# Where the partial sums of the last attention layer's denominators are added

## The chip, the cores and the metric

The kernel runs on the eight cores of one Trainium2 chip. Every core holds one image of the batch of eight and computes all four layers on it; the cores exchange nothing. The metric is the device time of the slowest core, in microseconds, as the median of several runs.

## The reference

Four attention layers follow one another on x of 8 x 256 x 32 x 32, that is 1024 pixels of 256 channels per image. The last of them, which the change touches, is the attention with eight heads of 32 channels:

```python
tokens = x.reshape(B, C, N).transpose(0, 2, 1)
qkv = (tokens @ w_proj + b_proj).reshape(B, N, NUM_HEADS, 3 * HEAD_DIM)
q, k, v = jnp.split(qkv, 3, axis=-1)
attn = jnp.einsum('bihd,bjhd->bijh', q, k) * SCALE
attn = jax.nn.softmax(attn, axis=2)
res = jnp.einsum('bijh,bjhd->bihd', attn, v).reshape(B, N, NUM_HEADS * HEAD_DIM)
out = res @ w_out + b_out + tokens
```

The softmax runs over the keys j, so every head and query needs a denominator: the sum of 1024 exponentials over j.

## The kernel before

Everything is fp32. The first three layers each have one head and end about 250 us into the span; they are not touched.

The last layer works in four blocks, numbered n = 0 to 3: a group of four heads (0 and 1, then the other group) by a half of the queries (512). A block has eight steps, one for each tile of 128 keys; s = 0 to 31 counts the steps over all blocks and jt = s mod 8 inside one. In a step, TensorE computes the scores of 128 keys by 512 queries for each of the four heads (`score3`, line 672), ScalarE takes their exponentials out of PSUM (`exp3`, line 910) into one of three SBUF buffers of 128 x 2048 (`probs3`, in turn), and TensorE multiplies the buffer with the values (`weigh3`, line 681). The buffers are made of other tensors, so the profile calls them h, probs and probs.

The denominators are sums over keys, thus over partitions and over the eight tiles. The tiles of steps jt = 0 to 6 are added up elementwise in SBUF by six adds at jt = 1 to 6 (the first adds tiles 0 and 1): `sums3`, line 337. Two buffers `sum3` serve the blocks in turn, called sum and raw in the profile. Then `denominators` (lines 698 to 710) sums over partitions with matmuls against ones: eight matmuls from `sum3` (line 706) and eight from the last tile, jt = 7 (line 709).

Until now each add is cut by columns. POOL takes columns 0 to cut(s), VectorE the rest. The cut is at 1900, 1600 and 1300 columns in blocks 0, 1 and 2, and at 768 from step 21 on (`WIDE_FROM`), when VectorE has no more maxima to take.

Each engine has its own instruction order, written out by hand, and semaphores between them:

- `exp3(s)` refills the buffer of step s - 3 and waits until that has been weighed and added (lines 896 to 905): for the add of s - 3; for a jt of 0, for the add after it; for a jt of 7, for the denominators instead.
- `sums3(s)` waits for all four exponentials of step s and for the add before.
- `denominators(n - 1)` stands in TensorE's order in step jt = 1 of block n, before the scores of heads 2 and 3 of that step; those of block 3 come at the very end. Up to step 20 it stands behind the weighing of the step before, from step 21 on ahead of it.
- ScalarE copies the denominators to SBUF (`copy_denominators`, line 923) between the exponentials of heads 1 and 2 of step jt = 1, and the unnormalised heads at jt = 0 (line 916).
- VectorE turns and inverts the denominators at jt = 2 to 5 (lines 1208, 1216, 1218) and multiplies with the heads at jt = 5 (line 1221).
- The exponentials need a row maximum for each head and query. Up to step 19 TensorE also computes scores for the coming blocks (`row_max3`, line 641), three sets a step at first and then two, and VectorE reduces them (line 1189). When a block's 16 are there VectorE negates them (`negate`, line 1197), TensorE turns them into rows at jt = 4 (`turn_max3`, line 651), ScalarE copies them (line 894) and SyncE's queue puts them beside the queries.
- VectorE's part of the add of step s - 1 stands in its order at step s between these, before any third maximum.
- At the end the output projection (`project`, line 694) and the last additions (line 1226) follow the final denominators and weighing.

Of the kernel before, what the change touches and what calls it, by code (L numbers as in the profile page):

```python
# [21 lines left out]
ALU = mybir.AluOpType  # L22
# [8 lines left out]
NT = N // P  # L31
CH = 512
# [6 lines left out]
HG = P // D  # L39
# [11 lines left out]
PB3 = 3  # L51
# [1 line left out]
STEP_MAX = PAIRS // NT  # L53
LEAD = 4
MAX_FIRST = 4
CUT = (1900, 1600, 1300)
CUT_AFTER = 768
HALF = HG // 2
DEN_AT = 1
DIVIDE_AT = 2  # L60
# [25 lines left out]
def build(nc, x, consts, small_dram, w_gn, w2, w3, out):  # L86
    ctx = ExitStack()
    with ctx:
# [3 lines left out]
        def sem(name):  # L92
            return ctx.enter_context(nc.semaphore(name))

        def sems(name, n):
            return [sem(f"{name}{i}") for i in range(n)]
# [7 lines left out]
        h = sb("h", [P, CT, N])  # L104
# [44 lines left out]
        t_row, row_max, full_max, bias, den, rden = (sb(n, [P, NT]) for n in ("t_row", "row_max", "full_max", "bias", "den", "rden"))  # L149
# [9 lines left out]
        probs3 = [h.rearrange("p t n -> p (t n)"), probs[:, 0:2, :].rearrange("p b n -> p (b n)"), sb("probs3", [P, HG * CH])]  # L159
        probs3 = [b.rearrange("p (h n) -> p h n", h=HG) for b in probs3]  # L160
        sum3 = [sb("sum3", [P, HG * CH]), raw23[:, 0:HG * CH]]
# [34 lines left out]
        max3_made, max3_done, neg_done, rows_made, rows_done = (sem(n) for n in ("max3_made", "max3_done", "neg_done", "rows_made", "rows_done"))  # L196
        rows_placed = sems("rows_placed", BLK)
        ring3_full, ring3_free, pv3_made, pv3_copied = sem("ring3_full"), sem("ring3_free"), sem("pv3_made"), sem("pv3_copied")
        sum3_done = sems("sum3_done", 2)
        inverted, heads_div, proj_made, out_done, stored = (sem(n) for n in ("inverted", "heads_div", "proj_made", "out_done", "stored"))  # L200

        def tile(t):
# [2 lines left out]
        def chunk(ch):  # L205
            return slice(ch * CH, (ch + 1) * CH)
# [66 lines left out]
        def ring(*use):  # L273
            n = RING.index(use)
            return n, banks[:, RING_BANK[n], :]
# [6 lines left out]
        def sums_before(s):  # L282

            return s // NT * (NT - 2) + min(s % NT, NT - 2)
# [11 lines left out]
        WIDE_FROM = MAXIMA_OVER + 1  # L296
# [22 lines left out]
        def rows_copied(n):  # L319
            return (ring3_free, ring("rows", n, 0)[0] + 1) if n else (rows_done, 1)  # L320

        def cut(s):
            return CUT_AFTER if s >= WIDE_FROM else CUT[s // NT]

        def sums3(eng, tt, s, by):

            n, jt = s // NT, s % NT
            at = slice(0, cut(s)) if by == 0 else slice(cut(s), HG * CH)
            eng.wait_ge(ring3_free, ring("score", s, HG - 1)[0] + 1)
            if jt == 1 and n >= 2:  # L330
                eng.wait_ge(ring3_full, ring("den", n - 2, 0)[0] + 1)
            if jt > 1:
                eng.wait_ge(sum3_done[by], sums_before(s) - 1)  # L333
                if cut(s) != cut(s - 1):
                    eng.wait_ge(sum3_done[1 - by], sums_before(s) - 1)  # L335
            step, before = (probs3[k % PB3].rearrange("p h n -> p (h n)")[:, at] for k in (s, s - 1))
            tt(sum3[n % 2][:, at], before if jt == 1 else sum3[n % 2][:, at], step, ALU.add).then_inc(sum3_done[by], 1)  # L337

        def stack(eng, n, of_group, done):

# [49 lines left out]
        def _(pe):  # L390
# [307 lines left out]
            def denominators(n):  # L698

                use, dst = ring("den", n, 0)  # L700
                pe.wait_ge(ring3_free, ring_before(use))
                last = n * NT + NT - 1
                for by in range(2):
                    pe.wait_ge(sum3_done[by], sums_before(last))
                for hd in range(HG):
                    mm(dst[D * hd:D * (hd + 1), :], ones[:, :], sum3[n % 2][:, chunk(hd)], start=True, stop=False)  # L706
                pe.wait_ge(ring3_free, ring("score", last, HG - 1)[0] + 1)
                for hd in range(HG):
                    ins = mm(dst[D * hd:D * (hd + 1), :], ones[:, :], probs3[last % PB3][:, hd, :], start=False, stop=True)  # L709
                ins.then_inc(ring3_full, 1)  # L710
# [19 lines left out]
            for s in range(STEPS3):  # L730
                n, jt = s // NT, s % NT
# [36 lines left out]
        def _(act):  # L768
# [127 lines left out]
            def exp3(s, heads_of_step):  # L896
                if s >= PB3 and heads_of_step[0] == 0:
                    before = s - PB3
                    act.wait_ge(pv3_made, before + 1)
                    if before % NT == NT - 1:  # L900
                        act.wait_ge(ring3_full, ring("den", before // NT, 0)[0] + 1)
                    else:
                        for by in range(2):
                            act.wait_ge(sum3_done[by], sums_before(before if before % NT else before + 1))
                if s == PB3 - 1:
                    act.wait_ge(unit_lo, qk_before(len(UNITS)))
                for hd in heads_of_step:
                    use, src = ring("score", s, hd)
                    act.wait_ge(ring3_full, use + 1)  # L909
                    run(probs3[s % PB3][:, hd, :], src, ACT.Exp, scale=SCALE_D).then_inc(ring3_free, 1)  # L910
# [22 lines left out]
            for s in range(STEPS3):  # L933
                n, jt = s // NT, s % NT
# [11 lines left out]
        @block.gpsimd  # L946
        def _(pool):
            tt = nc.gpsimd.tensor_tensor

            pool.wait_ge(set_for_pool, 1)  # L950
            pool.wait_ge(small_loaded, DMA)
            for l in range(2):
                tt(bq_wide[:, l, :, :], ones[:, 0:1].unsqueeze(2).to_broadcast([P, CT, P]), col(l, "bq").unsqueeze(2).to_broadcast([P, CT, P]),
                   ALU.mult).then_inc(bq_wide_set, 1)

            def attend(l):
                for it in range(NT):
                    pool.wait_ge(exp_done[l], it + 1)
                    tt(rden[:, it:it + 1], den[:, it:it + 1], neg_one[:, :], ALU.pow).then_inc(rden_done[l], 1)  # L959
                    pool.wait_ge(rden_done[l], it + 1)  # L960
                    tt(probs[:, it % PB, :], probs[:, it % PB, :], rden[:, it:it + 1].to_broadcast([P, N]), ALU.mult).then_inc(p_done[l], 1)  # L961

            for l in range(3):
                if l < 2:
                    pool.wait_ge(ve_made[l], 1)
                    tt(rstd[:, :], ve[:, :], neg_half[:, :], ALU.pow).then_inc(rstd_made[l], 1)
                if l == 0:
                    pool.wait_ge(w2_loaded, DMA)
                    tt(gamma_wv, raw_v2, col(2, "gamma").to_broadcast([P, CT * C]), ALU.mult).then_inc(gamma_done, 1)
                attend(l)  # L970

            def place_ones(g):

                pool.wait_ge(acc_made[2], CT * (g + 1))
                nc.gpsimd.memset(stacks[g][1][ST:ST + 1, :, :].bitcast(F32), 1.0).then_inc(ones_placed, 1)
                pool.wait_ge(ones_placed, g + 1)

            def unit_low(n):
                kind, g, at = UNITS[n]
                if kind == "v":  # L980
                    return
                hi, lo = qk3[g]["qk".index(kind)]
                pool.wait_ge(unit_full, qk_before(n) + 1)
                tt(lo[:, chunk(at)], unit_whole(qk_before(n)), hi[:, chunk(at)].bitcast(F32), ALU.subtract).then_inc(unit_lo, 1)

            place_ones(0)
            for n in range(BESIDE):
                unit_low(n)

            pool.wait_ge(hi_done[3], CT + 1)  # L990
            tt(h_lo[:, 0, chunk(1)], xa[:, 0, chunk(1)], h_hi[:, 0, chunk(1)].bitcast(F32), ALU.subtract).then_inc(lo_done[3], 1)
            for n in range(BESIDE, len(UNITS)):
                unit_low(n)
                if UNITS[n] == ("q", 0, 1):
                    stack(pool, POOL_STACK, range(POOL_HEADS), pool_stacked)
            pool.wait_ge(unit_lo, qk_before(len(UNITS)))
            for g in range(1, NG):
                place_ones(g)
            for s in range(STEPS3):
                if 0 < s % NT < NT - 1:  # L1000
                    sums3(pool, tt, s, 0)


        @block.vector
        def _(dve):
            tt, ts, stt = nc.vector.tensor_tensor, nc.vector.tensor_scalar, nc.vector.scalar_tensor_tensor
# [237 lines left out]
            for s in range(STEPS3):  # L1244
                n, jt = s // NT, s % NT
                maxima = list(maxima_by(s))
                for c in maxima[0:1]:
                    row_max3(c)
                if n and 0 <= jt - DIVIDE_AT < DIVIDE_PARTS:
                    divide_heads(n - 1, jt - DIVIDE_AT)  # L1250
                for c in maxima[1:2]:
                    row_max3(c)
                if 0 < (s - 1) % NT < NT - 1:
                    sums3(dve, tt, s - 1, 1)
                for c in maxima[2:]:
                    row_max3(c)
            add_projection(0, range(1))
# [55 lines left out]
```

## Time and profile before

| | us |
|---|---|
| median of 3 runs | 413.68 |
| lowest, highest run | 412.12, 414.2 |
| profiled execution: span of core 7, the slowest | 411.5 |
| spans of all cores | 400.5 to 411.5 |
| busy: TensorE, VectorE, ScalarE, POOL | 361.5, 279.0, 175.0, 166.3 |

The span runs from the first to the last instruction of the core. PE is TensorE, PEld its weight loads, DVE is VectorE, ACT is ScalarE, POOL is GpSimd. The profile records no time of the profiled execution other than its spans.

A row of the timeline gives start, duration, engine, line of the kernel, operation, what it writes and reads, and a count where rows of a kind are merged; the brackets hold how long the engine was idle just before and who released it. A VectorE or POOL row's duration includes time in which the instruction had begun but could not proceed.

### The profile page before, as it was taken

The page shows a single profiled execution, that of the slowest core. Times are in us where ns is not written, and L with a number is a line of the kernel's source. Part 1 is how long each engine was busy: PE and PEld are TensorE (multiplying, and loading weights), DVE is VectorE, ACT ScalarE, POOL GpSimd, SP SyncE. Part 2 cuts the span into 40 slices and gives each one's busy share as a digit, 9 for nine tenths or more (in the row PEclk, how much of TensorE's full clock was granted, in tenths as well). Part 3 has the DMA queues.
Part 4 walks back from the last instruction along what each step waited for, and adds up shares of the span by engine and source line. Part 5 has one row for each costly group of instructions (what it writes and reads, how often), then busy time and mean ns, then how long its engine had stood idle before and what let it go on. Part 6 is the DMA issues. An engine that isn't in the chain of part 4 may idle for free. (4 is left out here: it accounts for less than half of the span.)

```text
span 411.5 us, 4772 instructions; the slowest of 8 cores (400.5 to 411.5 us)
## 1 busy us (share of the span) xinstructions
PE 361.5 (88%) x1824; PEld 243.4 (59%) x1824; DVE 279.0 (68%) x357; ACT 175.0 (43%) x305; POOL 166.3 (40%) x98
## 2 busy tenths in 40 slices
PE   0799999997999999978999997897799779799966
PEld 0689787886887788766875574544344334333322
DVE  1646697426567954569536656779967996994974
ACT  1332554203336532358440144355445545567820
POOL 1102464000045630049442053459724960665950
PEclk9989999988899999986999999689859989999999
DMA  7900000000000000000003233660000000000002
GB/s 150 310 9 1 0 2 1 2 0 0 2 0 0 2 2 0 0 2 0 0 2 94 60 73 82 153 157 1 1 2 0 2 0 0 2 2 2 0 25 76
DMA packets 6342, 12.48 MB, mean 30 GB/s; under 512 B 2064, under 2 KB 2192, under 8 KB 6320
## 3 DMA queue, kind: packets, MB, share of 16 engines
q1 hardware_dynamic: 5840, 11.64, 10.7%
q0 software_dynamic: 192, 0.39, 0.4%
q8 instruction: 14, 0.23, 0.2%
q10 hardware_dynamic: 288, 0.15, 0.2%
q14 instruction: 8, 0.07, 0.1%
HBM read 4.80 MB, written 1.05 MB: 14 GB/s over the span
## 5 line engine op out<-in xcount | busy, mean ns | idle before, releaser
L1189 DVE TENSOR_REDUCE head_max<-banks 128x1 f32<-128x1024 f32 x48 | 57.2, 1214 | 17.5 <-PE banks L641 17.2
L396 PE MATMUL banks<-turned,v_hi 128*128 128x512 f32 x192 | 62.8, 409 | 0.0
L910 ACT ACTIVATE probs<-banks 128x512 f32<-128x512 f32 x84 | 46.2, 604 | 33.9 <-PE banks L672 23.3
L672 PE MATMUL banks<-turned 97*128 97x512 f32 x128 | 53.4, 472 | 2.8 <-ACT probs L910 2.5
L672 PEld LDWEIGHTS banks<-turned 97*128 97x128 f32 x128 | 25.7, 206 | 41.5 <-issue 15.1
L959 POOL TENSOR_TENSOR rden<-den,neg_one 128x1 f32<-128x1 f32 x24 | 13.0, 540 | 91.7 <-ACT probs L812 91.6
L961 POOL TENSOR_TENSOR probs<-probs,rden 128x1024 f32<-128x1024 f32 x24 | 45.4, 1894 | 1.9
L641 PE MATMUL banks<-turned 96*128 96x512 f32 x96 | 35.7, 460 | 11.0 <-DVE head_max L1189 11.0
L396 PEld LDWEIGHTS banks<-turned,v_hi 128*128 128x128 f32 x192 | 35.1, 192 | 9.1 <-issue 2.9
L1105 DVE TENSOR_TENSOR turned<-banks,turned 128x512 fp32r<-128x512 f32 x48 | 31.0, 684 | 13.7 <-ACT turned L818 13.7
L812 ACT ACTIVATE probs<-banks,bias 128x1024 f32<-128x1024 f32 x24 | 26.8, 1117 | 29.7 <-DVE bias L1098 25.4
L396 PE MATMUL banks<-turned,v_lo 128*128 128x512 f32 x96 | 38.2, 398 | 0.0
L818 ACT ACTIVATE turned<-banks 128x512 fp32r<-128x512 f32 x48 | 26.6, 596 | 24.1 <-PE banks L518 24.1
L1094 DVE TENSOR_REDUCE row_max<-banks 128x1 f32<-128x1024 f32 x24 | 29.3, 1219 | 8.4 <-PE banks L396 6.6
L1201 DVE TENSOR_REDUCE half_max<-banks 128x1 f32<-128x512 f32 x32 | 21.0, 687 | 17.4 <-PE banks L625 17.4
L910 ACT ACTIVATE h<-banks 128x512 f32<-128x512 f32 x44 | 24.6, 601 | 16.5 <-PE banks L672 11.9
L641 PEld LDWEIGHTS banks<-turned 96*128 96x128 f32 x96 | 20.6, 224 | 18.3 <-DVE head_max L1189 14.3
L518 PE MATMUL banks<-ident_mean,probs 128*128 128x128 f32 x192 | 27.7, 289 | 3.0 <-DVE turned L1105 3.0
L518 PEld LDWEIGHTS banks<-ident_mean,probs 128*128 128x128 f32 x192 | 22.9, 148 | 10.0 <-issue 7.2
L681 PE MATMUL banks<-probs,raw 128*32 128x512 f32 x168 | 26.4, 705 | 0.0
L1110 DVE SCALAR_TENSOR_TENSOR xa<-banks,o_b,xa 128x512 f32<-128x512 f32 x12 | 9.0, 750 | 25.3 <-PE banks L396 25.3
L396 PE MATMUL banks<-h_hi,u_hi 128*128 128x512 f32 x64 | 25.9, 404 | 0.0
(167 smaller groups left out, 697.1 us busy)
## 6 DMA issues: line engine op xcount, KB each, us to landing
raw<-in_w SPq DMA_DIRECT2D x4, 512.0 KB, 10.9
turned<-u_lo SPq DMA_DIRECT2D x24, 64.0 KB, 2.0
turned<-v_lo SPq DMA_DIRECT2D x12, 128.0 KB, 2.3
turned<-v_hi SPq DMA_DIRECT2D x12, 128.0 KB, 2.4
turned<-u_hi SPq DMA_DIRECT2D x18, 64.0 KB, 2.0
xa<-in_x SPq DMA_DIRECT2D x4, 256.0 KB, 5.8
out<-xa SPq DMA_DIRECT2D x4, 256.0 KB, 2.5
raw<-in_w SPq DMA_DIRECT2D x1, 768.0 KB, 11.8
```

Of the source, the lines that this page charges most:

```text
L396: ins = mm(dst, lhs[i], rhs[j], start=first and n == 0, stop=last and n == 2)
L518: ins = nc.tensor.transpose(turn_bank(half)[:, j, :], probs[:, it % PB, tile(half * TCH + j)], ident)
L641: ins = mm(banks[:, MAX_BANK + 2 * (c % 2) + half, :], stacks[g][0][0:ST, hd, tile(it)], stacks[g][1][0:ST, hd, chunk(half)], start=True, ...
L672: mm(dst, stacks[g][1][0:ST + 1, hd, tile(jt)], stacks[g][0][0:ST + 1, hd, chunk(ch)], start=True, stop=True).then_inc(ring3_full, 1)
L681: ins = mm(banks[D * hd:D * (hd + 1), 3, :], v3[:, jt, (n // NCH * HG + hd) * D:(n // NCH * HG + hd + 1) * D], probs3[s % PB3][:, hd, :], ...
L812: run(probs[:, it % PB, :], pair(2 * (it % 2)), ACT.Exp, bias=bias[:, it:it + 1], scale=SCALE_C if l < 2 else 1.0, accum_out=den[:, it:it ...
L818: run(turned_half(0, it, half), turn_bank(half), ACT.Copy).then_inc(turned_hi[l], 1)
L910: run(probs3[s % PB3][:, hd, :], src, ACT.Exp, scale=SCALE_D).then_inc(ring3_free, 1)
L961: tt(probs[:, it % PB, :], probs[:, it % PB, :], rden[:, it:it + 1].to_broadcast([P, N]), ALU.mult).then_inc(p_done[l], 1)
L1094: link(nc.vector.tensor_reduce(row_max[:, at], pair(2 * (it % 2)), AX_X, ALU.max))
L1105: tt(turned_half(1, it, half), turn_bank(half), turned_half(0, it, half).bitcast(F32), ALU.subtract).then_inc(turned_lo[l], 1)
L1189: nc.vector.tensor_reduce(head_max[:, c // PAIRS, c % PAIRS:c % PAIRS + 1], max_banks(c), AX_X, ALU.max).then_inc(max3_done, 1)
```

## The change

The constants CUT and CUT_AFTER go, and so does VectorE's part of every add. POOL adds all 2048 columns of each of the 24 adds. One semaphore takes the place of two; the add now waits only for POOL's own add before it, and TensorE and ScalarE wait for one semaphore.

```diff
-CUT = (1900, 1600, 1300)
-CUT_AFTER = 768
...
-        sum3_done = sems("sum3_done", 2)
+        sum3_done = sem("sum3_done")
...
-        def cut(s):
-            return CUT_AFTER if s >= WIDE_FROM else CUT[s // NT]
-
-        def sums3(eng, tt, s, by):
+        def sums3(s):
 
             n, jt = s // NT, s % NT
-            at = slice(0, cut(s)) if by == 0 else slice(cut(s), HG * CH)
-            eng.wait_ge(ring3_free, ring("score", s, HG - 1)[0] + 1)
+            nc.gpsimd.wait_ge(ring3_free, ring("score", s, HG - 1)[0] + 1)
             if jt == 1 and n >= 2:
-                eng.wait_ge(ring3_full, ring("den", n - 2, 0)[0] + 1)
+                nc.gpsimd.wait_ge(ring3_full, ring("den", n - 2, 0)[0] + 1)
             if jt > 1:
-                eng.wait_ge(sum3_done[by], sums_before(s) - 1)
-                if cut(s) != cut(s - 1):
-                    eng.wait_ge(sum3_done[1 - by], sums_before(s) - 1)
-            step, before = (probs3[k % PB3].rearrange("p h n -> p (h n)")[:, at] for k in (s, s - 1))
-            tt(sum3[n % 2][:, at], before if jt == 1 else sum3[n % 2][:, at], step, ALU.add).then_inc(sum3_done[by], 1)
+                nc.gpsimd.wait_ge(sum3_done, sums_before(s) - 1)
+            step, before = (probs3[k % PB3].rearrange("p h n -> p (h n)") for k in (s, s - 1))
+            nc.gpsimd.tensor_tensor(sum3[n % 2][:, :], before if jt == 1 else sum3[n % 2][:, :], step, ALU.add).then_inc(sum3_done, 1)
...
-                for by in range(2):
-                    pe.wait_ge(sum3_done[by], sums_before(last))
+                pe.wait_ge(sum3_done, sums_before(last))
...
-                        for by in range(2):
-                            act.wait_ge(sum3_done[by], sums_before(before if before % NT else before + 1))
+                        act.wait_ge(sum3_done, sums_before(before if before % NT else before + 1))
...
-                    sums3(pool, tt, s, 0)
+                    sums3(s)
...
-                if 0 < (s - 1) % NT < NT - 1:
-                    sums3(dve, tt, s - 1, 1)
```

## Rows read from the trace of the kernel before

**Rows 1.** Head of the page: the slowest core's span, and all cores' spans.

```profile
span 411.5 us, 4772 instructions; the slowest of 8 cores (400.5 to 411.5 us)
```

**Rows 2.** Stretches of core 7: length, busy time by engine, TensorE's granted clock, DMA.

```profile
272.20:313.80 41.60, 35.74 (x183) 17.09 (x183) 34.40 (x27) 20.33 (x36) 25.55 (x6) 0.84 0.07 17
313.80:350.70 36.90, 31.40 (x177) 14.87 (x176) 33.58 (x28) 19.33 (x36) 22.22 (x7) 0.91 0.00 1
350.70:379.80 29.10, 25.71 (x155) 10.06 (x154) 23.35 (x18) 18.37 (x36) 17.97 (x6) 0.94 0.01 2
379.80:398.80 19.00, 14.67 (x74) 5.32 (x73) 18.28 (x10) 12.12 (x24) 16.80 (x6) 1.00 0.00 0
```

**Rows 3.** Timeline of VectorE, core 7: adds (L337), negation (L1197), division (L1221).

```profile
282.35 3.32 DVE L1197 TENSOR_SCALAR bq_wide<-head_max 128x512 f32<-128x512 f32 x1
...
292.57 4.17 DVE L337 TENSOR_TENSOR sum<-sum,probs 128x148 f32<-128x148 f32 x1
...
330.60 0.68 DVE L1221 TENSOR_TENSOR raw<-probs,rden 128x512 f32<-128x512 f32 x1
...
379.78 1.49 DVE L337 TENSOR_TENSOR raw<-h,probs 128x1280 f32<-128x1280 f32 x1 [1.04 <-ACT probs L910]
...
395.78 2.91 DVE L337 TENSOR_TENSOR raw<-raw,h 128x1280 f32<-128x1280 f32 x1
```

**Rows 4.** Timeline of ScalarE, core 7: exponentials of steps 7 and 9.

```profile
296.92 0.60 ACT L910 ACTIVATE probs<-banks 128x512 f32<-128x512 f32 x1 [1.58 <-DVE sum L337]
...
308.85 1.08 ACT L910 ACTIVATE h<-banks 128x512 f32<-128x512 f32 x2
```

**Rows 5.** Timeline of TensorE, core 7: rows turned, maxima, weighing (L681), denominators.

```profile
285.73 1.08 PE L651 MATMUL banks<-ident_mean,bq_wide 128*32 128x128 f32 x32 [1.67 <-DVE bq_wide L1197]
...
297.93 1.22 PE L641 MATMUL banks<-turned 96*128 96x512 f32 x2 [3.00 <-DVE head_max L1189]
...
310.07 1.04 PE L706 MATMUL banks<-sum,ones 128*32 128x512 f32 x8
...
313.96 1.07 PE L681 MATMUL banks<-h,raw 128*32 128x512 f32 x8
...
317.04 1.06 PE L681 MATMUL banks<-probs,raw 128*32 128x512 f32 x8
...
375.41 1.06 PE L706 MATMUL banks<-sum,ones 128*32 128x512 f32 x8 [0.42 <-ACT h L910]
...
385.60 1.06 PE L681 MATMUL banks<-h,raw 128*32 128x512 f32 x8
...
387.72 1.06 PE L681 MATMUL banks<-probs,raw 128*32 128x512 f32 x8
...
398.83 1.34 PE L706 MATMUL banks<-raw,ones 128*32 128x512 f32 x8 [4.09 <-DVE raw L337]
```

**Rows 6.** Short stretches of core 7, columns as in rows 2.

```profile
286.70:290.40 3.70, 3.70 (x16) 1.29 (x12) 3.70 (x4) 1.79 (x3) 3.07 (x1) 0.54 0.02 2
...
297.00:306.40 9.40, 8.47 (x27) 3.72 (x27) 7.91 (x7) 3.41 (x6) 3.93 (x1) 0.50 0.01 2
...
398.80:402.50 3.70, 3.67 (x21) 1.16 (x24) 1.12 (x2) 0.00 (x0) 0.00 (x0) 0.59 0.19 71
```

**Rows 7.** Timeline of POOL, core 7: six of its 24 adds, all in line 337.

```profile
272.23 4.26 POOL L337 TENSOR_TENSOR sum<-h,probs 128x1900 f32<-128x1900 f32 x1 [7.51 <-ACT probs L910]
...
281.15 4.23 POOL L337 TENSOR_TENSOR sum<-sum,h 128x1900 f32<-128x1900 f32 x1
...
292.34 4.23 POOL L337 TENSOR_TENSOR sum<-sum,probs 128x1900 f32<-128x1900 f32 x1 [2.57 <-ACT probs L910]
...
313.81 3.62 POOL L337 TENSOR_TENSOR raw<-probs,h 128x1600 f32<-128x1600 f32 x1 [12.88 <-ACT h L910]
...
353.80 2.94 POOL L337 TENSOR_TENSOR sum<-sum,h 128x1300 f32<-128x1300 f32 x1
...
379.82 3.14 POOL L337 TENSOR_TENSOR raw<-h,probs 128x768 f32<-128x768 f32 x1 [4.51 <-ACT probs L910]
```

## The prediction

> **What bounds the kernel now.** I read the cores first: the time is the slowest core's, core 7, 11 us behind the fastest, and all run the same program [rows 1]. Then the stretches of core 7. Block n of the last layer is taken from the first POOL add of the block to the first of the next: 41.6, 36.9 and 29.1 us; the last one lasts 19.0 us up to the final denominators, and a tail of 12.7 us follows to the span's end [rows 1, 2]. In the first two TensorE is busy 35.7 of 41.6 us and 31.4 of 36.9, VectorE 34.4 and 33.6; no engine is full, so waits decide.
>
> The waits are of one kind. An add of the denominators cannot begin on either engine before the four exponentials of its step are there, and ScalarE may not refill one of the three buffers before the add that reads it is over: exp3(s) waits for the add of s-3 (for s-3 = 0 mod 8 of the add after it, for s-3 = 7 mod 8 of the denominators). The slower of the two halves counts. VectorE's half is small, 148 columns in block 0, yet one took 4.17 us: it began at 292.57 and was over 0.2 us after POOL's add, which ran from 292.34 for 4.23. ScalarE, which needed it, came free at 296.92, TensorE's next maximum at 297.93 after 3.00 us of nothing [rows 3 to 5, 7]. Then TensorE ran 9.4 us at a granted clock of 0.50, the 1.2 GHz level [rows 6]. So VectorE's adds, which look cheap, wait for the whole POOL add beside them, and all VectorE work behind them, the maxima, waits too.
>
> In the last block the same exclusion costs something else. The two halves take turns: VectorE's 1280 columns take 1.49 us when it has its turn at once, 2.91 beside a POOL add; POOL's 768 columns took 3.14 us [rows 3, 7], though by its longer adds they should be 1.8. One add of both halves comes every 3.1 us: from the first POOL add at 379.82 to VectorE's last end at 395.78 + 2.91 = 398.69 are 18.9 us for six [rows 3, 7]. The final denominators start right then, at 398.83, after TensorE has stood 4.09 us [rows 5]. There the adds are the bound.
>
> The Trainium skill (SBUF — State Buffer, section on the shared port pair) says that of a VectorE operation with two SBUF inputs and a GpSimd operation reading SBUF the second to come is blocked for the whole instruction; the rows of 4.17 and 2.91 us agree.
>
> **The change, part by part.** *The price of a POOL add.* 1300 columns took 2.94 us, 1900 took 4.23 [rows 7]: 2.15 ns a column. 2048 are 148 more than 1900, so 4.23 + 0.32 = 4.55 us. Between adds that nothing holds up I read about 0.12 us, so the spacing is 4.67 and a block's six adds take 5 x 4.67 + 4.55 = 27.9 us, if POOL never waits. Bounds: 4.4, if the rows hold some waiting on VectorE, to 4.75, if the copy with other buffers is as the 1600-column ones (3.62 us, 2.26 ns a column): 27.0 to 29.2 a block.
>
> By the Trainium skill (GPSIMD Engine Reference, section on elementwise cycle accounting) a 2048-column fp32 add takes 4497 ns on GpSimd and 2293 on VectorE; the sum would be some 0.3 us a block smaller by it. It also speaks against putting the whole on POOL; the 1.49 us of 1280 columns, 1.16 ns each, agree that VectorE is nearly twice as fast.
>
> *The ring that this makes.* The six adds of a block begin after the exponentials of its step 1. These need the last add of the block before: for blocks 1 and 2 the denominators (TensorE, from 310.07) to the next POOL add at 313.81 are 3.7 us; for block 3, with another order of TensorE's work, from 375.41 to 379.82 are 4.4 us [rows 5, 7]. With 0.1 us of waking, no block can be shorter than 27.9 + 3.8 = 31.7 us (32.4 for block 2). Within a block I step it through, from its first add at 0: adds end at 4.6, 9.2, 13.9, 18.6, 23.2, 27.9; exponentials of step 3 wait until 4.6, step 4 follows at 7, steps 5 and 6 stand at 10 and 14, step 7 waits until 18.6, the next block's 0 until 23.2, its 1 until 27.9. The exponentials are always there before POOL's turn.
>
> *Block 0* of core 7. Its first two adds come at the pace of the steps as now. Adds 1 to 4 stand at 272.2, 276.9, 281.6, 286.2, so add 4 ends at 290.8 and not, as VectorE's does, at 296.74. The negation (line 1197) waited 3.32 us for POOL's third add, which ended at 285.38 [rows 3, 7]; that now ends near 286.2, so the maxima's rows and step 5 come 0.8 us later: the exponentials of 5, over at 292.3 now by the POOL add that they release at 292.34, end at 293.1, of 6 3.2 later at 296.3. Step 7 no longer stands 3.00 us nor runs at half clock: at the 3.1 to 3.3 us a step that full clock gives (313.96 to 317.04 from weighing to weighing [rows 5]), 7 ends at 299.5, 8 at 302.7; the sixth add ends at 302.4. Then 4.9 us to the first add of block 1 (308.85, when the exponentials of step 9 start, to 313.81 [rows 4, 7]): 307.7 for 313.8, so -6.1. Ends: 272.2 + 27.9 + 3.8 = 303.9, the ring's own limit (-9.9), and no gain, if the half clock only moves there (0). I take -6.0, as the steps give it.
>
> *Block 1*: now 36.9; it takes 31.8, as TensorE at full clock has 28 us of work there (31.4 busy; a mean clock of 0.91 [rows 2] is 18% of the 36.9 us at half rate, 6.6 us, which would be 3.3): -5.1. Bounds 31.2 to 34: -5.7 to -2.9. *Block 2*: now 29.1, with VectorE's halves; then 32.4: +3.3 (bounds +2.4 to +4.6). *Block 3*: 18.9 become 27.9 + 0.1: +9.1 (+8.2 to +10.3). What was hidden here is nothing: POOL's adds end the chain. Steps 30 and 31 are done long before.
>
> *The clock.* In blocks 2 and 3 without maxima a step costs TensorE 2.1 us (385.60 to 387.72 [rows 5]); at a 4.67 us pace it idles 2.6 of them. After 3.00 us idle it fell to 0.50; after 1.67 us idle before 285.73 it was at 0.54 over 286.7 to 290.4 [rows 5, 6]. So a fall is likely but not sure. At 0.50 the denominators, weighing and scores before block 3's first add take some 2.8 us more; with a chance of about a third, +1.0 (0 to 2.8). Before the final denominators TensorE will have idled 7 us, not 4.09. The tail now ran at 0.59 for its first 3.7 us [rows 6]; I add 1.0 (0 to 2) for a longer stretch at the low level. The tail's work is otherwise the same.
>
> *On VectorE*, 24 adds go. Its maxima get free, which is what blocks 0 and 1 gain; in block 3 it has nothing else to do, so it gains nothing. One wait between the two engines, where the cut changed, goes too; it lies inside block 2's 29.1. No DMA and no matmul changes.
>
> **The sum.** -6.0 - 5.1 + 3.3 + 9.1 + 1.0 + 1.0 = +3.3 us on the 411.5 us span. The median of the runs, 413.68, is 2.2 above that span, for what lies around it and for the spread of runs; with the same surroundings: 413.68 + 3.3 = 417.0. All cores share the ring after block 0, so the one that enters block 1 last remains the slowest.
>
> **The rivals.**
> *Not slower* (0.30): block 0 and the clock are kinder. The ring's limit is firm from block 1 on: 31.8 + 32.4 + 28.0 against 36.9 + 29.1 + 18.9 are +7.3. If TensorE's clock stays at 1.00 throughout, +2.0 of my sum go: 415.0. If block 0 also runs at the ring's limit, -9.9, the sum is -2.6: 411.1. The deciding point is whether block 0 gives back 7.3 or more. For it: the stall of step 7 was VectorE's alone; against: steps 5 and 6 come too late for POOL to run unbroken, by the steps above.
> *The port* (0.10): VectorE's division (line 1221, two SBUF inputs, 0.68 us at 330.60 with POOL idle [rows 3]) and the negation now meet a POOL that is busy 27.9 of 31.8 us, with longer adds. Each can wait 4.6 us with the maxima, and so TensorE, behind it. I count it nothing, since at step 5, where the division comes, exponentials are 2 us ahead of POOL; if that cover is not there, 3.9 us less 2 in blocks 1 and 2: +4, 421. The Trainium skill (SBUF — State Buffer, shared port pair) would have the wait as long as the instruction in front; the negation's 3.32 us agree.
> *Block 0 gives nothing* (0.07): the low clock after the negation's longer wait holds TensorE through steps 5 to 8: -1 in place of -6, so 422.
> *The forecast* has 0.53: 415.8 to 419.5.
>
> **The range.** 411.8 to 421.5 leaves out about 1 in 10 on each side. Faster by over 0.5% (about what a measurement of this kernel can tell from no change), under 411.6: 0.08. Within: 0.28, most of the first rival. Slower, above 415.75: 0.64.
>
> **What would show it.** POOL's adds at 4.5 to 4.7 us, back to back in all blocks; the first add of blocks 1, 2, 3 at 307.7, 339.5 and 372 to 373; the final denominators near 401, after 7 us of idle TensorE; no exponential waiting for VectorE, all for POOL; VectorE's line 1221 up to 4.6 us long. It is wrong if an add takes under 4.3 us, if block 1 stays above 34 us (TensorE or maxima bound it), or if block 0 is under 33 us.

## The result and the profile after

The changed kernel took 419.61 us as the median of four runs (415.49 to 419.67), the kernel before 413.27 in the same comparison: 1.0149 times as long, 95% interval 1.0081 to 1.0217. Run again beside the experiments it took 419.04 us, 1.0083 times as long (1.0049 to 1.0116). By the two intervals it is slower by 0.5 to 2.2%. The forecast was 417.0 with a range from 411.8 to 421.5.

The profiled execution of the changed kernel is its fastest run, 415.49 us, with a span of 413.7 on the slowest core. That is why its span is only 2.2 us above that of before. Line numbers shift: the adds are line 329 now, exponentials 900, weighing 673, denominators 697 and 700, maxima 1179, negation 1187, division 1211.

The stretches of core 7 (length, busy time of TensorE, its weight loads, VectorE, ScalarE and POOL, granted clock, DMA), cut at the first add of each block as in [rows 2]:

```profile
271.80:305.20 33.40, 29.77 (x183) 15.05 (x183) 26.58 (x21) 19.92 (x36) 27.43 (x7) 1.00 0.13 30
305.20:337.50 32.30, 29.48 (x177) 13.76 (x176) 24.30 (x22) 18.84 (x36) 27.68 (x6) 1.00 0.01 1
337.50:372.50 35.00, 30.03 (x156) 11.13 (x154) 15.93 (x14) 18.34 (x36) 27.61 (x7) 0.80 0.01 1
372.50:400.70 28.20, 16.18 (x74) 5.87 (x76) 1.03 (x2) 12.10 (x24) 27.33 (x6) 0.82 0.02 9
400.70:413.70 13.00, 9.29 (x34) 2.94 (x34) 4.63 (x7) 0.60 (x1) 0.00 (x0) 0.79 0.16 61
```

Against [rows 2]: 41.6 became 33.4, 36.9 became 32.3, 29.1 became 35.0, and the 19.0 of the last block 28.2. The clock went from 0.84 and 0.91 up to 1.00 in the first two, and from 0.94 and 1.00 down to 0.80 and 0.82 in the last two.

The timeline of POOL, core 7 of the changed kernel. Here are adds that answer to [rows 7], one more that was held up, and a pair of which one was:

```profile
271.83 4.58 POOL L329 TENSOR_TENSOR sum<-h,probs 128x2048 f32<-128x2048 f32 x1 [6.01 <-ACT probs L900]
276.56 4.56 POOL L329 TENSOR_TENSOR sum<-sum,probs 128x2048 f32<-128x2048 f32 x1
...
291.19 4.58 POOL L329 TENSOR_TENSOR sum<-sum,probs 128x2048 f32<-128x2048 f32 x1 [0.68 <-ACT probs L900]
...
305.19 4.58 POOL L329 TENSOR_TENSOR raw<-probs,h 128x2048 f32<-128x2048 f32 x1 [4.68 <-ACT h L900]
...
319.36 4.84 POOL L329 TENSOR_TENSOR raw<-raw,h 128x2048 f32<-128x2048 f32 x1
...
337.51 4.57 POOL L329 TENSOR_TENSOR sum<-probs 128x2048 f32<-128x2048 f32 x1 [3.91 <-ACT probs L900]
...
346.94 9.54 POOL L329 TENSOR_TENSOR sum<-sum,probs 128x2048 f32<-128x2048 f32 x2
...
361.31 4.52 POOL L329 TENSOR_TENSOR sum<-sum,probs 128x2048 f32<-128x2048 f32 x1
372.50 4.70 POOL L329 TENSOR_TENSOR raw<-h,probs 128x2048 f32<-128x2048 f32 x1 [6.66 <-ACT probs L900]
...
396.06 4.49 POOL L329 TENSOR_TENSOR raw<-raw,h 128x2048 f32<-128x2048 f32 x1
```

Most adds take 4.5 to 4.6 us, forecast 4.55, and inside a block POOL waits just once, 0.68 us. The gap between blocks is 4.68 us before block 1, 3.91 before block 2 and 6.66 before block 3; there the denominators are computed. What the other engines do meanwhile stands in ScalarE's and VectorE's timelines, core 7 of the changed kernel:

```profile
309.85 2.06 ACT L900 ACTIVATE probs<-banks 128x512 f32<-128x512 f32 x4 [1.66 <-POOL raw L329]
...
329.00 1.08 ACT L900 ACTIVATE probs<-banks 128x512 f32<-128x512 f32 x2 [2.65 <-POOL raw L329]
...
386.68 2.06 ACT L900 ACTIVATE h<-banks 128x512 f32<-128x512 f32 x4 [2.63 <-POOL raw L329]
```

```profile
281.62 4.45 DVE L1187 TENSOR_SCALAR bq_wide<-head_max 128x512 f32<-128x512 f32 x1
...
318.70 1.07 DVE L1211 TENSOR_TENSOR raw<-probs,rden 128x512 f32<-128x512 f32 x1
...
347.73 4.33 DVE L1211 TENSOR_TENSOR raw<-probs,rden 128x512 f32<-128x512 f32 x1
```

ScalarE waits for POOL where it had waited for VectorE ([rows 4]). The negation is 4.45 us long for 3.32 [rows 3], one division 4.33 us for 0.68.

And TensorE's timeline, core 7 of the changed kernel, for [rows 5]:

```profile
286.13 1.08 PE L643 MATMUL banks<-ident_mean,bq_wide 128*32 128x128 f32 x32 [2.44 <-DVE bq_wide L1187]
...
357.30 2.17 PE L664 MATMUL banks<-turned 97*128 97x512 f32 x4 [2.10 <-ACT probs L900]
...
365.98 1.94 PE L697 MATMUL banks<-sum,ones 128*32 128x512 f32 x8 [1.09 <-POOL sum L329]
...
400.69 1.93 PE L697 MATMUL banks<-raw,ones 128*32 128x512 f32 x8 [10.19 <-POOL raw L329]
```

Eight denominator matmuls take 1.94 us where they took 1.06: the granted clock had fallen to the 1.2 GHz level around the 2.10 us of idle time before 357.30, and it stayed down for 12 us (window view of the same core):

```profile
355.20:357.30 2.10, 0.00 (x1) 0.03 (x1) 0.00 (x0) 0.74 (x2) 1.96 (x2) 0.83 0.00 0
357.30:369.50 12.20, 10.55 (x36) 3.50 (x40) 0.00 (x0) 4.97 (x10) 8.39 (x2) 0.50 0.01 2
```

**All cores.** The cores enter block 0 at times that differ by 10 us within one execution. The length from the first add of block 0 to the end leaves that out. Worked out from the start of the first add of each block, the end of the last add, and the span, each of the eight cores:

| us | block 0 | block 1 | block 2 | last adds | tail | first add to end |
|---|---|---|---|---|---|---|
| before | 41.6 to 41.8 (6 cores), 37.1 (2) | 36.7 to 36.9 | 29.1 to 29.2 | 18.9 | 12.7 to 12.9 | 139.2 to 139.5 (6), 134.9 (2) |
| changed | 33.4 (7), 34.9 (1) | 32.3 | 34.7 to 35.2 | 28.0 to 28.3 | 12.8 to 13.7 | 141.6 to 142.4 (7), 143.5 (1) |
| changed, run again | 34.9 (7), 33.4 (1) | 32.3 | 34.9 to 35.2 | 27.9 to 28.2 | 12.8 to 13.4 | 143.1 to 143.7 (7), 141.6 (1) |

The last layer's blocks thus got 2 to 3 us longer on seven cores of the first profile (141.6 to 142.4 against 139.3) and 4 us on seven cores of the second (143.1 to 143.7), measured against the six cores of before that lost the clock in block 0. They are 7 to 9 us longer than on the two cores of before that had not lost it there. What is left of the difference between the medians is put down to when the slowest core happens to enter block 0: at 272.2 in the profile of before, at 271.8 in the first one of the changed kernel, and at 273.3 in its second one, which had a span of 416.4. The change does not touch that part of the program. For the executions that were not profiled this is not shown.

### The profile page after: what moved, and what is told of

Same layout as the page of the kernel before. It is cut to its first block, busy times and chain, and to the rows that moved or that the text cites. A ratio compares the mean times of both kernels' runs of the same rounds, so it can differ in the third digit from the quotient of the medians.

```text
span 413.7 us, 4700 instructions; the slowest of 8 cores (406.8 to 413.7 us)
## 1 busy us (share of the span) xinstructions
PE 358.6 (87%) x1824; PEld 241.1 (58%) x1824; DVE 236.2 (57%) x333; ACT 174.1 (42%) x305; POOL 193.7 (47%) x98
## 4 chain that ended last, share of the span: by engine, by line
PE 57%; POOL 18%; DVE 15%; ACT 4%; DMA 2%; issue 2%; POOLq 1%; SPq 0%; ACTq 0%; DVEq 0%
PE banks L388 31%; POOL raw L329 12%; POOL sum L329 6%; DVE row_max L1084 4%; PE banks L510 3%; PE banks L664 3%; PE banks L633 3%; PE banks L673 3%; PE banks L617 3%; PE banks L461 3%; DVE turned L1095 2%; DVE full_max L1087 2%; DMA xa<-in_x 2%; DVE head_max L1179 2%; ACT probs L803 1%
## 5 line engine op out<-in xcount | busy, mean ns | idle before, releaser
L803 ACT ACTIVATE probs<-banks,bias 128x1024 f32<-128x1024 f32 x24 | 26.8, 1117 | 29.0 <-DVE bias L1088 25.4
L1095 DVE TENSOR_TENSOR turned<-banks,turned 128x512 fp32r<-128x512 f32 x48 | 30.8, 684 | 13.5 <-ACT turned L809 13.5
L633 PE MATMUL banks<-turned 96*128 96x512 f32 x96 | 32.5, 424 | 2.3 <-DVE head_max L1179 2.3
L329 POOL TENSOR_TENSOR raw<-raw,probs 128x2048 f32<-128x2048 f32 x7 | 31.9, 4551 | 1.0
L1191 DVE TENSOR_REDUCE half_max<-banks 128x1 f32<-128x512 f32 x32 | 21.0, 688 | 18.9 <-PE banks L617 18.9
L510 PE MATMUL banks<-ident_mean,probs 128*128 128x128 f32 x192 | 26.1, 277 | 5.3 <-DVE turned L1095 4.4
L510 PEld LDWEIGHTS banks<-ident_mean,probs 128*128 128x128 f32 x192 | 21.4, 140 | 12.2 <-POOL probs L951 5.6
L329 POOL TENSOR_TENSOR sum<-sum,probs 128x2048 f32<-128x2048 f32 x6 | 27.6, 4606 | 1.4 <-ACT probs L900 0.7
L388 PE MATMUL banks<-h_hi,u_lo 128*128 128x512 f32 x64 | 25.0, 391 | 0.0
## 6 DMA issues: line engine op xcount, KB each, us to landing
raw<-in_w SPq DMA_DIRECT2D x1, 768.0 KB, 12.9
```

The costliest lines, as they stand in the source:

```text
L329: nc.gpsimd.tensor_tensor(sum3[n % 2][:, :], before if jt == 1 else sum3[n % 2][:, :], step, ALU.add).then_inc(sum3_done, 1)
L388: ins = mm(dst, lhs[i], rhs[j], start=first and n == 0, stop=last and n == 2)
L510: ins = nc.tensor.transpose(turn_bank(half)[:, j, :], probs[:, it % PB, tile(half * TCH + j)], ident)
L633: ins = mm(banks[:, MAX_BANK + 2 * (c % 2) + half, :], stacks[g][0][0:ST, hd, tile(it)], stacks[g][1][0:ST, hd, chunk(half)], start=True, ...
L803: run(probs[:, it % PB, :], pair(2 * (it % 2)), ACT.Exp, bias=bias[:, it:it + 1], scale=SCALE_C if l < 2 else 1.0, accum_out=den[:, it:it ...
L1095: tt(turned_half(1, it, half), turn_bank(half), turned_half(0, it, half).bitcast(F32), ALU.subtract).then_inc(turned_lo[l], 1)
```

## The experiments

Theory: in the changed kernel POOL's chain of adds bounds all blocks. Blocks 0 and 1 gain since VectorE no longer waits behind POOL's adds; blocks 2 and 3 lose since an add of 4.7 us replaces a pair of 3.05. A fallen clock adds to the loss at the denominators. Lengths below are from the first add to the end, by core, unless said.

**1. The early part alone.** All columns on POOL up to step 20, the old cut after it (`CUT_LATE` holds it now); the counts that each engine waits for follow.

```diff
-CUT = (1900, 1600, 1300)
-CUT_AFTER = 768
+CUT = (2048, 2048, 2048)
+CUT_LATE = 768
```

> All 2048 columns on POOL up to step 20, the old cut at 768 from step 21 on: only the early part of the change. Ring theory (POOL's chain of adds bounds every block of the changed kernel, blocks 0 and 1 gain because VectorE stops waiting behind POOL's adds): block 0 33.4 us and block 1 32.3 as in the changed kernel, block 2 four long and two split adds, 18.8 + 6.2 + 4.5 = 29.5 us, last block 19.0 and tail 12.8: 86.5 us from the first add of block 1 to the end (before: 97.7), core span near 399 us, some 0.965 of the kernel before. Rival (the gain of blocks 0 and 1 is the accident of an earlier clock state and not of the add): blocks 0 and 1 at 41.6 and 36.9 in some cores, ratio 0.99 to 1.0.

Measured: blocks 33.4 or 34.9, 32.3 and 30.1 to 30.9 us, last adds 18.9, tail 12.8 to 13.5; 127.5 to 130.3 us in all. Median 404.62, ratio 0.9812 (0.9758 to 0.9867). The gain of the early part is there on every core, so it is no accident. Block 2 was 0.6 to 1.4 us longer than expected. The expectation's 86.5 us is a slip: its own terms add up to 93.6, and 94.8 were measured on core 6. Its 0.965 compared the new span with the 413 us of a run; the ratio is 0.981.

**2. The late part alone.** The old cuts, and all columns on POOL from step 21.

```diff
-CUT_AFTER = 768
+CUT_LATE = 2048
```

> The old cuts up to step 20, all columns on POOL from step 21 on: only the late part of the change. Ring theory: blocks 0 and 1 as before (41.6 and 36.9, or 37.1 for cores that enter in the high clock), two adds of block 2 longer by 1.6 us each and a fall of the clock: 32 to 35 us for 29.2, last block 28.1 for 19.0, tail 13: span near 424 us, +9 to +15 on the kernel before. Rival (late adds were hidden in part): last block under 25 us.

Measured: 427.39 us (one run). Block 0 as before (41.7 or 37.1), block 1 36.8, once 38.3, block 2 33.9 to 34.1, last adds 27.9 to 28.5, tail 12.4 to 13.5: 153.4 to 153.7 where block 0 took 41.7, which is 14 us more than before. Nothing of the longer late adds was hidden. The two parts add up: about -9 to -12 us from the first and +14 from this one, and +2 to +4 from both together.

**3. Does VectorE wait because its add reads SBUF twice?** In the kernel before, VectorE's part of the add up to step 20 becomes a maximum over the same columns of the new tile: same place in the order, same waits, one SBUF input. Nothing writes these columns of the sums then, so they are filled once at the start of the program, and the denominators lack them.

```diff
+            if by == 1 and s < WIDE_FROM:
+                k = sums_before(s)
+                eng.tensor_reduce(half_max[:, k // NCH, k % NCH:k % NCH + 1], step, AX_X, ALU.max).then_inc(sum3_done[by], 1)
+                return
...
+            nc.vector.memset(sum3[0][:, :], 1.0)
```

> The kernel before with VectorE's part of the adds of steps below 21 replaced by a maximum over the same columns of the new tile alone (one SBUF input, the same place and waits, about the same time of its own); those columns are thus left out of the denominators. It tells whether VectorE waits for POOL because its add has two SBUF inputs. Port theory: each takes 0.2 to 0.9 us, never 4; block 0 about 33 us, block 1 29 to 32 (POOL's adds of 1600 columns leave it to TensorE), block 2 27 to 29. Rival (it is the mere place of the piece in VectorE's order, or the wait for the exponentials): block 0 and 1 stay at 41.6 and 36.9 us.

Measured: block 0 32.4 to 32.5 us on all eight cores, block 1 30.0 to 34.5, block 2 25.3 (26.8 on one). 119.4 to 125.0 us in all, 399.01 us for the profiled execution. VectorE's timeline, core 3 of this kernel (line 339 is the maximum), for the 4.17 us of [rows 3]:

```profile
287.70 0.29 DVE L339 TENSOR_REDUCE half_max<-h 128x1 f32<-128x148 f32 x1
...
290.87 0.29 DVE L339 TENSOR_REDUCE half_max<-probs 128x1 f32<-128x148 f32 x1
...
321.15 0.60 DVE L339 TENSOR_REDUCE half_max<-h 128x1 f32<-128x448 f32 x1
...
342.40 0.92 DVE L339 TENSOR_REDUCE half_max<-probs 128x1 f32<-128x748 f32 x1
```

POOL was adding meanwhile (same core), so the first piece lies wholly beside an add:

```profile
285.37 4.25 POOL L341 TENSOR_TENSOR sum<-sum,probs 128x1900 f32<-128x1900 f32 x1
```

The piece's own time is about as it was. In the kernel before, one of VectorE's adds, which began just before POOL's, shows it (core 7):

```profile
276.58 0.30 DVE L337 TENSOR_TENSOR sum<-h,probs 128x148 f32<-128x148 f32 x1
```

Place and waits are as they were too, and 9 us of block 0 are gone on the cores that had 41.7. Blocks 1 and 2 came out partly beside the expectation: up to 34.5 us where 29 to 32 were expected, and 25.3 where 27 to 29 were. So the wait goes with what the add does in SBUF and not with its place. The edit takes away the second input and the wide output at once. A transposition of the changed kernel (core 7) tells them apart: it has one SBUF input and an output of 512 columns, lies wholly inside the POOL add that began at 305.19, and takes as long as with POOL idle (0.71 us at 370.31).

```profile
306.56 0.70 DVE L1198 STREAM_TRANSPOSE rden<-probs 128x512 f32<-128x512 f32 x1
```

A wide output alone thus brings no wait, which leaves the second SBUF input. The Trainium skill (SBUF — State Buffer, section Who interferes with whom) says that a `tensor_reduce` on this chip never contends with GpSimd, and a two-input operation does; the 0.29 and 4.17 us agree with both halves.

**4 and 5. The clock.** The changed kernel with useless matmuls into a PSUM bank that is free from step 21 on, from tensors that no one writes any more.

```diff
+            def keep_busy(times):
+                pe.wait_ge(max3_done, (BLK - 1) * PAIRS)
+                for _ in range(times):
+                    mm(banks[:, MAX_BANK + 3, :], stacks[1][1][0:ST, 0, tile(0)], stacks[1][0][0:ST, 0, chunk(0)], start=True, stop=True)
...
+                if s > WIDE_FROM and s < STEPS3 - 1:
+                    keep_busy(6)
...
+            keep_busy(38)
             denominators(BLK - 1)
```

> The changed kernel with useless matmuls into a free PSUM bank: 6 a step from step 22 on and 38 ahead of the final denominators, so that TensorE does not idle for long. Clock theory: the granted clock stays at 1.00 in block 2, block 2 takes 32.4 to 33 us in place of 35.0 and the tail 11.5 to 12.5 in place of 13.0; 3 to 4 us less than the changed kernel, the last block still 28.2. Rival (the 35.0 us come from the longer wait of the division on VectorE or from the order of the denominators): block 2 stays at 35 us.

Measured: median 417.25, ratio 1.0115 (1.0068 to 1.0162). Block 2 took 34.6 us on seven cores and 32.95 on one, not 32.4 to 33 on all. Two stretches each of core 7 and of core 6 of this kernel show what differed: TensorE was idle 2.2 us ahead of the denominators on both, and the clock fell on one.

```profile
365.80:368.00 2.20, 0.03 (x4) 0.06 (x5) 0.00 (x0) 0.10 (x2) 2.02 (x1) 1.00 0.00 0
368.00:371.50 3.50, 3.50 (x21) 1.08 (x24) 0.00 (x0) 1.56 (x3) 0.00 (x0) 0.61 0.02 5
```

```profile
359.10:361.30 2.20, 0.00 (x0) 0.03 (x1) 0.00 (x0) 0.09 (x2) 2.06 (x1) 1.00 0.00 0
361.30:365.00 3.70, 3.69 (x28) 1.64 (x29) 1.01 (x3) 2.07 (x4) 0.00 (x0) 1.00 0.02 4
```

And 38 matmuls at the end were too many: on core 7 the last denominators began at 404.54, POOL's last add had ended at 402.37, so the tail gained nothing. The next kernel mends both, with 8 more ahead of block 2's denominators and 27 at the end.

> As the kernel with useless matmuls, mended in two places: 8 more right ahead of block 2's denominators, where TensorE had still idled 2.2 us and its clock fell, and 27 instead of 38 ahead of the last ones, which had come 2.2 us late. Clock theory: granted clock 1.00 from step 21 to the end, block 2 takes 32.9 us on every core, last block 28.1 to 28.4, tail 11.0: 72.2 us from the first add of block 2 to the end, where the changed kernel takes 76.2; 4 us less than it. Rival (the low clock is nothing but a companion; what costs is the order of the work): block 2 stays near 35 us and the tail at 13.

Measured: block 2 33.0 us on all eight cores, last adds 28.8, tail 11.1 to 11.8; 140.1 to 140.8 us where block 0 took 34.9, against 143.1 to 143.7 of the changed kernel run beside it. Median 416.28, ratio 1.0058 (1.0011 to 1.0106). The stretches of core 1, blocks 2 and 3 and tail, have the clock at 1.00 throughout:

```profile
341.40:374.40 33.00, 31.18 (x183) 15.12 (x183) 15.52 (x14) 18.23 (x35) 27.73 (x7) 1.00 0.01 1
374.40:403.20 28.80, 27.96 (x135) 16.43 (x133) 1.39 (x2) 12.39 (x24) 28.03 (x6) 1.00 0.03 10
403.20:414.30 11.10, 7.27 (x34) 2.63 (x34) 4.62 (x7) 0.60 (x1) 0.00 (x0) 1.00 0.19 71
```

So the low clock costs 2.0 us in block 2 (35.0 against 33.0) and some 2 in the tail (13.0 against 11.1). The latter it cost before as well (12.8), so the clock's share in the late loss is 2 us and the adds' the rest. Of the expected 4 us only 3.3 came, as the last adds took 0.8 us longer. Some 0.4 of it lies in the first of them, which the division on VectorE holds up (core 1):

```profile
374.35 0.69 DVE L1222 TENSOR_TENSOR raw<-probs,rden 128x512 f32<-128x512 f32 x1
```

```profile
374.36 5.14 POOL L329 TENSOR_TENSOR raw<-h,probs 128x2048 f32<-128x2048 f32 x1 [4.55 <-ACT probs L911]
```

In the changed kernel that division began 0.4 us ahead of the add (372.09 against 372.50), and the add took 4.70 us. The other adds take a few hundredths more each, and why is left open.

**6 and 7. The late adds on VectorE alone.** As in experiment 1, with the cut at 0 from step 21, and then from step 19 on; the lines are those of the latter.

```diff
-CUT_AFTER = 768
+CUT_LATE = 0
...
-            return CUT_AFTER if s >= WIDE_FROM else CUT[s // NT]
+            return CUT_LATE if s >= WIDE_FROM - 2 else CUT[s // NT]
```

> All columns on POOL up to step 20, all columns on VectorE from step 21 on. Port theory: alone, VectorE adds 2048 columns in 2.3 us, less than the 3.05 us of the pair that takes turns: block 2 29 to 30 us (30.8 with the cut at 768), six adds of the last block in 14 to 15 us (19.0), as ScalarE's exponentials, 2.1 us a step, then set the pace, tail 11 to 13: core span near 394, ratio 0.96. Rival (the halves overlap in part, so that the cut is worth something): last block 19 us or more.

> As the one before, but VectorE takes the adds from step 19 on, while it still has the last maxima (two a step up to step 19) to take. If POOL's long adds bound block 2, it takes 26 to 27 us, 3 us less than with the change of engine at step 21; if the maxima behind VectorE's adds do (2.3 us of adds and 2.3 of maxima a step), no gain.

Measured for step 21: block 2 30.7 to 30.9 us, last adds 15.1, tail 11.1 to 12.2; median 399.52, ratio 0.959 (0.952 to 0.966). For step 19: block 2 25.1 on all cores, last adds 15.1, tail 11.1; 118.5 us on all eight, median 395.17, ratio 0.9471 (0.9382 to 0.956). VectorE's timeline in the last block, core 5 of the latter (adds are line 347), for the 2.91 us of 1280 columns in [rows 3]:

```profile
367.07 2.29 DVE L347 TENSOR_TENSOR raw<-h,probs 128x2048 f32<-128x2048 f32 x1 [1.04 <-ACT probs L920]
369.47 2.29 DVE L347 TENSOR_TENSOR raw<-raw,probs 128x2048 f32<-128x2048 f32 x1
...
379.87 2.29 DVE L347 TENSOR_TENSOR raw<-raw,h 128x2048 f32<-128x2048 f32 x1
```

VectorE by itself adds all 2048 columns in 2.29 us, which is less than its 1280 took beside POOL. The pair of halves that were meant to run at once cost 3.05 us, nearly the sum of what each takes (1.49, and for POOL's 768 columns an estimated 1.8 from its longer adds). The Trainium skill (GPSIMD Engine Reference, section on elementwise cycle accounting) gives 2293 and 4497 ns for the two engines; 2.29 and 4.57 us agree. The tail is 11.1 as in experiment 5: TensorE stood 1.06 us ahead of the last denominators, where it had stood 4.09 [rows 5], and did not lose its clock. Block 2 came out 1 to 2 us under the 26 to 27 that were expected.

**8. The changed kernel again**, beside experiments 5 to 7.

> The changed kernel once more, on this chip. Ring theory: block 0 33.4 or 34.9 us, block 1 32.3, block 2 34.7 to 35.2, last block 28.2 and tail 13.0 on every core, median 1.01 to 1.015 of the kernel before; what differs from run to run is when the slowest core enters block 0.

Its blocks stand in the table above, all as expected to 0.4 us; the ratio, 1.0083, lies just under the 1.01 to 1.015 expected. What was not expected is which of the two lengths block 0 has. The stretches before and after the maxima's rows are turned, of core 6 (34.95 us) and of core 5 (33.36 us):

```profile
285.10:287.60 2.50, 0.04 (x1) 0.00 (x0) 2.50 (x2) 0.60 (x1) 2.36 (x2) 1.00 0.00 0
287.70:290.70 3.00, 3.00 (x35) 2.42 (x36) 2.14 (x2) 0.97 (x2) 3.00 (x1) 0.51 0.00 0
```

```profile
277.50:280.00 2.50, 0.05 (x5) 0.03 (x4) 2.50 (x2) 0.60 (x1) 2.36 (x2) 1.00 0.00 0
280.00:283.00 3.00, 3.00 (x44) 1.63 (x44) 3.00 (x3) 1.69 (x3) 3.00 (x1) 1.00 0.00 1
```

TensorE idles 2.5 us behind the negation, which waits for POOL's add, on both; on core 6 the clock falls to the 1.2 GHz level for 3 us and more, on core 5 it does not. That is where the two lengths, 1.5 us apart, part.

**9. Block 2 wholly on VectorE**, from step 16 on.

> As the version with VectorE from step 19 on, with the change of engine moved to step 16, so that blocks 2 and 3 are wholly VectorE's and blocks 0 and 1 wholly POOL's. In block 2 VectorE then has two maxima (2.3 us) and an add (2.3 us) in each of steps 17 to 19, against POOL's 4.7 us an add. If POOL's adds 17 and 18 were the bound: block 2 under 25.1 us, ratio below 0.947. If the sum on VectorE is (4.6 to 4.9 us a step with the division's pieces): 25 to 26 us, no gain.

Measured: median 393.47, ratio 0.9458 (0.9413 to 0.9503), not apart from experiment 7. By core it is 119.2 us against 118.5: block 1 is longer by 3.3 us, as VectorE's first add comes later in its order than POOL's, and block 2 takes 22.5. To switch at step 16 gains nothing over step 19.

**10. No POOL at all.**

> All adds on VectorE in all blocks, POOL idle. Each step costs VectorE 2.3 us for the add and 2.3 or 3.5 for the maxima. Port theory: nothing waits for the port, so the sums count: block 0 at least 23.4 + 14.4 = 38 us, block 1 18.7 + 14.4 + 3 = 36 us, block 2 25 to 26, last block 15. So blocks 0 and 1 are worse than all on POOL (33.4 and 32.3), though an add alone takes half as long. Rival (VectorE's adds are free in the early blocks too): 33 us or less.

Measured: 404.68 us (one run). Blocks 37.4, 36.4 and 23.2 us, last adds 15.1, tail 11.1; 122.6 to 123.5 us on seven cores. Blocks 0 and 1 are worse than with POOL (33.4 or 34.9, and 32.3), as VectorE's busy time adds up there (on core 1 34.75 of 37.3 us and 33.85 of 36.4), yet the whole is 10 us below the lowest run of the kernel before on the same chip, 414.65. So the ways stand in this order, in medians: POOL early and VectorE late 393 to 395, VectorE alone 405, divided by columns 413 to 416, POOL alone 419 to 420 us. The kernel before and the changed one are the two last.

## Why the prediction was right, and where its sizes were off

The sign and the main mechanism, POOL's chain of adds that bounds every block, were right; several sizes were off, and the clock's part most of all. 417.0 was forecast and 419.61 measured, in the range, though just above the 415.8 to 419.5 of the forecast's own case. Against the 139.3 us from first add to end that [rows 7] and the span give for core 7, +3.3 was forecast; the two profiles of the changed kernel show +2.3 to +4.4. On core 7 of the first it is +2.6, and that this is so near +3.3 is partly luck: block 0 gave 2.2 us more than its term, block 2 cost 1.6 us more than its two terms, block 1 gave 0.6 less and the tail cost 0.7 less.

- *The add* at 4.55 us was 4.5 to 4.6; the spacing 4.7. Right, and the last block's +9.1 with it: 27.9 to 28.3 for 18.9. The upper bound of 4.75 us does not follow from its row: 2.26 ns a column make 4.63 us.
- *Block 0*, -6.0: measured -8.2 with the clock up, -6.7 with it down. The first add of block 1 came at 305.2, not 307.7. The step that was off is steps 5 to 8: the exponentials of 5 ended at 291.1, not 293.1. The clock stayed at 1.00 there, where it had been 0.54 ([rows 6]), although TensorE idled longer; the cores on which it fell took 1.5 us more, which is most of the 2 us.
- *Block 1*, -5.1: -4.5. The ring was 32.3 us, not 31.8, on all cores. The six adds took 28.4 us (305.19 to 333.60) for 27.9: where a division or a negation on VectorE ends at the start of an add, the add takes a few tenths more, as the 4.84 us of one add and the 9.54 of two show. I had counted only the other direction.
- *Block 2*, +3.3 and +1.0 for the clock: +5.5 to +6.0. This is the term that was mis-sized. Experiment 5 gives 33.0 us without the fall, so 0.6 us more than the ring, and 2.0 us for the clock on every core in place of 1.0. The step behind it said "with a chance of about a third"; at these denominators the clock was down on all eight cores of both profiles (eight matmuls in 1.93 or 1.94 us), for 12 us on the one shown. The bound of 2.8 us for a fall held; the chance given to it was much too low.
- *The tail*, +1.0: about +0.3. Idle time grew from 4.09 to 10.19 us, not 7, and cost little more; the low clock was in the tail of before already.
- *The rivals.* "Not slower" needed block 0 to give back 7.3 us; it gave 8.2 in the first profile, but block 2 then lost 5.9 us where its sum held 3.3. "The port" happened as written, a division of 4.33 us, and was covered: block 1 is 32.3 with one of 1.07 and block 2's excess is the clock's. "Block 0 gives nothing" did not happen.
- "The one that enters block 1 last remains the slowest" left out that the entry to block 0 varies from run to run: the slowest core entered it at 272.2 before, at 271.8 and 273.3 in the changed kernel, and at 274.2 in experiment 5, and single cores differ by up to 10 us, which is more than the whole sum. So the median's +6.3 and +4 or so are no finer test of the terms than the lengths by core.

I read that the halves take turns in the last block, and costed their replacement by POOL alone. That VectorE alone would be faster than the pair followed from the same rows (1.49 us for 1280 columns) and I did not draw it; with POOL alone early it is worth 5%.

## What to carry to other kernels

In these runs, dividing an fp32 add with two SBUF inputs between VectorE and POOL cost about the sum of both halves, and whatever stood behind the smaller half waited for the larger. Look for this wherever two engines halve an operation. Here it paid to give the whole add to POOL where VectorE had other work that did not wait for POOL (the maxima from PSUM, 1.2 us each with POOL busy or idle), and to VectorE where it had none. The best place to switch was two steps before the other work ended.

Look at the stage, not at the mean: the same edit gave back 9 to 12 us early and cost 14 late. And compare stages from a common event on each core when the cores enter at different times.

## What the runs showed of the hardware that was not expected

- An idle time of 2.1 to 2.5 us on TensorE brought the granted clock from 1.00 to 0.50 on some cores and not on others, with the same program (2.20 us: 0.61 and 1.00 after it; 2.50 us: 0.51 and 1.00). Once down it stayed there for 3 us in one place and for 12 in another, in which TensorE was busy 10.55 of 12.20 us.
- The waits behind POOL's adds cost as much again through the clock. In block 0 of the kernel before six cores took 41.7 us and two 37.1; of the latter, core 0 kept its clock over the 20 us in which core 7 was at 0.50 for 9.4 [rows 6], with waits of TensorE of at most 1.88 us for the 3.00 of core 7. On core 7 the clock had been at 0.54 already over the 3.7 us from 286.7 on, after 1.67 us idle [rows 5, 6]; core 0 stood 1.65 us there and kept it. So its 3.00 us may be in part a consequence of the first fall. The stretch of core 0, kernel before:

```profile
286.50:306.50 20.00, 16.19 (x89) 7.69 (x86) 17.09 (x14) 10.73 (x20) 9.58 (x3) 1.00 0.01 1
```

  Without these waits block 0 took 32.45 us on all eight cores (experiment 3).
- The negation has one input, yet it waits for POOL as the two-input adds do: it ends some 0.3 us behind the end of POOL's add and is 4.45 us long beside it, against 0.43 with POOL idle (experiment 10). Its output has 512 columns, as that of the transposition of 0.70 us, which did not wait. What makes the two differ is left open.
- Useless matmuls bought back 3.3 us, by keeping the clock. Experiment 7 has the same tail of 11.1 us without them.
